# Ten constant matmuls ahead of the weight products, and a re-ordered last graph, in a graph-attention kernel

**Trace summary.** How to read it: one execution, slowest core, us unless ns; L and a number is a source line. 1 busy time by engine, 2 the same in 40 slices (tenths; PEclk the granted TensorE clock), 3 DMA queues, 4 the chain that set the end, 5 groups by cost and what they waited for, 6 DMA issues and landing times.

```text
span 1435.4 us, 17617 instructions
## 1 busy us (share of the span) xinstructions
PE 1417.0 (99%) x6240; PEld 1173.3 (82%) x6240; DVE 842.1 (59%) x1633; ACT 487.2 (34%) x920; POOL 554.3 (39%) x518
## 2 busy tenths in 40 slices
PE   8999999999999999999999999999999999999996
PEld 6888888888888888888888888888888888888885
DVE  5456655556556556556566556565565565565546
ACT  5332333323433323433323433324333234333232
POOL 1113344423344323444333444233443233443335
PEclk9999999999999999999999999999999999999998
DMA  7124432344332344323344323444323443333332
GB/s 281 49 74 147 138 104 81 124 138 146 123 98 95 124 144 146 117 84 108 130 146 146 105 73 125 136 146 132 94 92 124 142 146 117 92 102 127 118 118 88
DMA packets 82721, 173.02 MB, mean 121 GB/s; under 512 B 10640, under 2 KB 10640, under 8 KB 78608
## 3 DMA queue, kind: packets, MB, share of 16 engines
q1 hardware_dynamic: 82704, 172.80, 37.9%
HBM read 105.64 MB, written 33.55 MB: 97 GB/s over the span
## 4 chain that ended last, share of the span: by engine, by line
PE 94%; DVE 1%; SPq 1%; issue 1%; DMA 1%; POOL 0%; ACT 0%; POOLq 0%; DVEq 0%
PE bank L222 23%; PE bank L223 23%; PE bank L224 23%; PE bank L248 8%; PE bank L249 8%; PE bank L250 8%; SPq L154 1%; PE bank L259 1%; PE bank L260 1%; PE bank L261 1%; DMA adj_raw<-in_adj 0%; DVE blocks L440 0%; POOL y L612 0%; DMA blocks<-in_wkT 0%; DVE stats L469 0%
## 5 line engine op out<-in xcount | busy, mean ns | idle before, releaser
L574 POOL TENSOR_TENSOR y<-y,bo_bc 128x512 f32<-128x512 f32 x128 | 162.1, 1298 | 678.2 <-DMA y<-in_x 678.2
L321 ACT ACTIVATE probs<-bank,neg_max 128x512 f32<-128x512 f32 x128 | 87.6, 685 | 525.0 <-DVE neg_max L435 525.0
L222 PE MATMUL bank<-m_vo_hi,x_t_hi 128*128 128x512 f32 x512 | 199.4, 389 | 0.0
L222 PE MATMUL bank<-x_t_hi,m_qk_hi 128*128 128x512 f32 x512 | 199.4, 389 | 0.0
L224 PE MATMUL bank<-m_vo_hi,x_t_lo 128*128 128x512 f32 x512 | 199.4, 389 | 0.0
L223 PE MATMUL bank<-x_t_lo,q_t_hi 128*128 128x512 f32 x512 | 199.4, 389 | 0.0
L223 PE MATMUL bank<-m_vo_lo,x_t_hi 128*128 128x512 f32 x512 | 199.4, 389 | 0.0
L224 PE MATMUL bank<-x_t_hi,q_t_lo 128*128 128x512 f32 x512 | 199.4, 389 | 0.0
L222 PE MATMUL bank<-x_t_hi,q_t_hi 128*128 128x512 f32 x512 | 199.4, 389 | 0.0
L224 PE MATMUL bank<-x_t_hi,m_qk_lo 128*128 128x512 f32 x512 | 199.4, 389 | 0.0
L223 PE MATMUL bank<-x_t_lo,m_qk_hi 128*128 128x512 f32 x512 | 199.4, 389 | 0.0
(11 more groups left out here) (73 smaller groups left out, 2059.8 us busy)
## 6 DMA issues: line engine op xcount, KB each, us to landing
x_t_raw<-in_xT SPq DMA_DIRECT2D x32, 1024.0 KB, 8.3
adj_raw<-in_adj SPq DMA_DIRECT2D x32, 1024.0 KB, 5.6
y<-in_x SPq DMA_DIRECT2D x32, 1024.0 KB, 5.2
p_raw<-blocks SPq DMA_DIRECT2D x512, 64.0 KB, 2.0
out_y<-y SPq DMA_DIRECT2D x30, 1024.0 KB, 10.3
out_y<-y SPq DMA_DIRECT2D x8, 256.0 KB, 2.0
probs<-in_wqT SPq DMA_DIRECT2D x4, 256.0 KB, 3.8
blocks<-in_wkT SPq DMA_DIRECT2D x4, 256.0 KB, 4.1
```

What stands on the lines that cost most here:

```text
L222: pe.matmul(bank[:], a_hi[:, c, a_cols], b_hi[:, c, :], start=(c == 0), stop=False)
L574: pool.tensor_tensor(y[par][:, i, :], y[par][:, i, :], bo_bc[:], ALU.add).then_inc(resid_ready, 1)
```

**Old kernel.**

| | before |
|---|---|
| time, median of 3 runs | 1436.67 us (1436.63 to 1437.68) |
| the profiled execution: its time, its span | 1437.17 us, 1435.4 us |
| PE (TensorE matmul) busy | 1417.0 us, 99% |
| VectorE (DVE) busy | 842.1 us, 59% |
| GpSimd (POOL) busy | 554.3 us, 39% |
| ScalarE (ACT) busy | 487.2 us, 34% |
| waits of PE in all | 6.3 us, one wait, for `v_lo` |

**Computes.**

```python
Q = x @ Wq
K = x @ Wk
V = x @ Wv
sc = jnp.einsum('bld,bmd->blm', Q, K) * scale
mask = adj == 0
sc = jnp.where(mask, -jnp.inf, sc)
all_inf = jnp.all(mask, axis=-1, keepdims=True)
sc = jnp.where(all_inf, 0.0, sc)
w = jax.nn.softmax(sc, axis=-1)
out = jnp.einsum('blm,bmd->bld', w, V)
y = x + out @ Wo + bo
return layer_norm(y, gamma, beta)      # over the features, eps 1e-5
```

**Patch.** Four things. Ten matmuls on a tile of ones are put ahead of TensorE's first product; they write a bank that the first product overwrites. The first chunk of Wk is loaded by ScalarE's DMA queue. In each step of the weight products the four high x high matmuls come first and wait only for the high parts. In the last graph half of the 16 moves are issued by ScalarE, between its last two copies of `v`; VectorE does two of its four splits after the first output chunk and two after the second; and VectorE, not ScalarE and GpSimd, finishes the last two chunks instead of the last one.

```diff
@@ block.sync
-            def move_blocks(b, first=False):
+            def move_blocks(b, first=False, quadrants=range(S)):
...
-                for s in range(S):
+                for s in quadrants:
...
+                    if k == 0 and w == 1:
+                        continue
                     sp.dma_start(w_raw[w][:, c, :], w_src[w][P * c:P * c + P, :]).then_inc(w_loaded[k], 16)
...
-            move_blocks(B - 1)
+            move_blocks(B - 1, quadrants=sync_quadrants)
             for g in range(2):
                 for i in range(R):
-                    if g == 0 or i < R - 1:
+                    if g == 0 or i < R - by_vector:
                         sp.wait_ge(end_out, R * g + i + 1)
                     else:
-                        sp.wait_ge(end_chunk_out, 1)
+                        sp.wait_ge(end_chunk_out, i - (R - by_vector) + 1)
@@ block.tensor
+            pe.wait_ge(warm_ready, 1)
+            warm = x_t[1][0]
+            for _ in range(WARM):
+                pe.matmul(left[0][:], warm[:, 0, cols(0)], warm[:, 0, :], start=True, stop=True)
             for k in range(2):
                 (a_hi, a_lo), (b_hi, b_lo) = w_part[2 * k], w_part[2 * k + 1]
                 for c in range(C):
+                    pe.wait_ge(w_hi, 2 * (C * k + c + 1))
+                    for d in range(C):
+                        pe.matmul(banks[4 * k + d][:], a_hi[:, c, cols(d)], b_hi[:, c, :], start=(c == 0), stop=False)
                     pe.wait_ge(w_lo, 2 * (C * k + c + 1))
                     for d in range(C):
                         bank = banks[4 * k + d]
-                        pe.matmul(bank[:], a_hi[:, c, cols(d)], b_hi[:, c, :], start=(c == 0), stop=False)
                         pe.matmul(bank[:], a_hi[:, c, cols(d)], b_lo[:, c, :], start=False, stop=False)
                         done = pe.matmul(bank[:], a_lo[:, c, cols(d)], b_hi[:, c, :], start=False, stop=(c == C - 1))
@@ block.scalar
-            def high_pt(b, i, p_pair):
-                act.wait_ge(moved, MOVES * b + MOVES)
+            def high_pt(b, i, p_pair, last=False):
+                if last:
+                    act.wait_ge(moved, MOVES * b + END_MOVES)
+                    act.wait_ge(moved_scalar, END_MOVES)
+                else:
+                    act.wait_ge(moved, MOVES * b + MOVES)
...
+            act.dma_start(w_raw[1][:, 0, :], w_src[1][:P, :]).then_inc(first_loaded, 16)
             for k in range(2 * C):
-                act.wait_ge(w_loaded[k], 32)
+                if k == 0:
+                    act.wait_ge(w_loaded[0], 16)
+                    act.wait_ge(first_loaded, 16)
+                else:
+                    act.wait_ge(w_loaded[k], 32)
...
-            for m in late:
+            high_v(B - 1, 1, late[0], left)
+            act.wait_ge(turned, STEPS * B)
+            act.wait_ge(pt_lo, STEPS * (B - 1))
+            for s in scalar_quadrants:
+                for t in range(S):
+                    act.dma_start(p_raw[Q * s:Q * s + Q, t], blocks[Q * t:Q * t + Q, s]).then_inc(moved_scalar, 16)
+            for m in late[1:]:
                 high_v(B - 1, 1, m, left)
             for i in range(R):
-                high_pt(B - 1, i, q_t)
+                high_pt(B - 1, i, q_t, last=True)
...
-            for i in range(R - 1):
+            for i in range(R - by_vector):
                 end_normalise(1, i)
@@ block.vector
+            dve.memset(x_t[1][0][:, 0, :].bitcast(F32), 1.0).then_inc(warm_ready, 1)
...
             end_output(0, 0, left)
-            for i in range(R):
-                low_pt(B - 1, i, q_t)
-            for i in range(1, R):
-                end_output(0, i, left)
+            low_pt(B - 1, 0, q_t)
+            low_pt(B - 1, 1, q_t)
+            end_output(0, 1, left)
+            low_pt(B - 1, 2, q_t)
+            low_pt(B - 1, 3, q_t)
+            end_output(0, 2, left)
+            end_output(0, 3, left)
             inverse_sums(B - 1, 1)
             for i in range(R):
                 end_output(1, i, right)
-            last = y[1][:, R - 1, :]
-            dve.wait_ge(end_rstd, 2 * R)
-            dve.wait_ge(end_scaled, 2 * R)
-            dve.scalar_tensor_tensor(last, last, rstd[:, 1, R - 1:R], beta_bc[:],
-                                     ALU.mult, ALU.add).then_inc(end_chunk_out, 1)
+            for i in range(R - by_vector, R):
+                chunk = y[1][:, i, :]
+                dve.wait_ge(end_rstd, R + i + 1)
+                dve.wait_ge(end_scaled, R + i + 1)
+                dve.scalar_tensor_tensor(chunk, chunk, rstd[:, 1, i:i + 1], beta_bc[:],
+                                         ALU.mult, ALU.add).then_inc(end_chunk_out, 1)
@@ block.gpsimd
                 end_deviation(k // R, k % R)
-                end_shift((k - 1) // R, (k - 1) % R)
+                if k <= 2 * R - by_vector:
+                    end_shift((k - 1) // R, (k - 1) % R)
```

More of the change, by code:

```diff
@@ L79, in graph_attention @@
         w_loaded = [sem(f"w_loaded{k}") for k in range(2 * C)]
+        first_loaded = sem("first_loaded")
         ln_loaded = sem("ln_loaded")
@@ L123, in graph_attention @@
         const_ready = sem("const_ready")
+        warm_ready = sem("warm_ready")
+        moved_scalar = sem("moved_scalar")
         def flat(t):
@@ L133, in graph_attention @@
         early, late = range(C - 2), range(C - 2, C)
+        WARM = 10
+        sync_quadrants, scalar_quadrants = range(S // 2), range(S // 2, S)
+        END_MOVES = 16 * S * (S // 2)
+        by_vector = 2
         block = ctx.enter_context(nc.Block())
```

**Predicted.** The prediction took PE (TensorE) to bound the kernel, with the rest to be won in the tail behind its last work. Front 2.7 + tail 2.5 + last additions 0.6 - slowed splits 0.6 = 5.2 us, so 1431.5 us, range 1429.8 to 1433.8.

**Outcome.** Run time stayed within half a per cent, down by 0.29%.

| | before | after |
|---|---|---|
| time, median of 10 runs each | 1437.01 us (1436.63 to 1437.68) | 1432.55 us (1432.25 to 1434.49) |
| ratio, with its 95% interval | | 0.9971 (0.9962 to 0.9979) |
| span of the profiled execution | 1435.4 us | 1430.8 us |
| PE busy | 1417.0 us | 1419.1 us |
| first query product starts | 30.53 us | 28.82 us |

A forecast was written before the change was run, and what follows sets the result against it.

The forecast's parts named there:

- Time won before TensorE's first product reaches the end, because TensorE waits nowhere else.: Whole kernel: PE, busy 1417.0 of 1435.4 us, waits only once, 6.3 us at the start, so time won there reaches the end.
- The constant matmuls bring the clock up, and the front wins 2.7 us.: Front: ten constant matmuls fill the wait, clock rises near 6.2, 96 products end near 27.8 instead of 30.5: 2.7 us won.
- real products start when the high parts are there, about 5.5: Front: constant matmuls run from about 1.3 to 5.6 us; real products start once the high parts are there, about 5.5.
- The moves on two queues let VectorE work without a gap, 2.5 us won in this stretch.: Tail: moves issued by about 1404.5, first output chunk slips to about 1406, VectorE then gapless to about 1428.1, not 1430.6.
- Two splits meet GpSimd's additions, 0.6 us off.: Tail: two splits now meet GpSimd's additions and may slow, so 0.6 us is taken off the gain.
- Two additions by VectorE at the end, 0.6 us won.: Very end: two additions at about 0.75 without GpSimd beside them replace waiting 0.44 and taking 1.74: 0.6 us won.
- The strongest way to the other side: ScalarE's moves take 1.2 us each, clock falls back before first product, VectorE's outputs 5 us later: 1439.6 us; slower 0.03.

**Why the prediction was right, and where it missed.**

The prediction named 1431.5 us, 5.2 us faster than 1436.67; measured were 1432.55, 4.46 faster than the 1437.01 of before in the same runs. The main cause of the outcome is that two stretches at the ends of the kernel became shorter: VectorE's wait for the block moves of the last graph, and the stretch at the start in which TensorE's products run at half speed. Each is shown by taking its part of the change away: with all sixteen moves on one queue again the kernel took 1435.61 us, 3.1 more, and without the constant matmuls 1435.12, 2.6 more. Against these stand the rest of the new front, which without the constant matmuls is 1.1 us slower than the old one (1435.12 against 1433.99 with only the last graph changed), and the splits between the output chunks, which cost 1.2 (1431.37 us with all four together). The finish of two chunks by VectorE brought 0.8 by the traces; no run takes it away alone. 3.1 + 2.6 - 1.1 - 1.2 + 0.8 makes 4.2, beside the 4.46 of the two medians and the 4.2 of their ratio. The terms of the last graph alone, 3.1 - 1.2 + 0.8, make 2.7, and the kernel with only that part changed gained 2.67.

Point by point:

- *Time won before TensorE's first product reaches the end, because TensorE waits nowhere else.* Right: the first query product came 1.71 us earlier, and so did the moves of the last graph, some 1370 us later.
- *The constant matmuls bring the clock up, and the front wins 2.7 us.* The mechanism was right, the size was not: 1.71. The step that failed is "real products start when the high parts are there, about 5.5". In the changed kernel they started at 6.93, because ScalarE's table load of 1.28 us ran at 4.43, after the weights had landed, in place of 0.74. The change had given ScalarE two waits ahead of its first operation, and the table load stood behind one of them. With both loads on one semaphore and a single wait the table load ran at 1.20, the first product came at 5.89, and the kernel took 1431.81 us, 0.74 less. That leaves 0.3 us of the miss: the first query product came at 28.12 there, where the prediction had 27.8. It is again the start. The high parts were there at 5.32, but the ten constant matmuls, begun at 1.46 and not at 1.3, held TensorE until 5.89 and not 5.6; from the first product to the first query product 22.23 us passed, and 22.3 were reckoned. In the changed kernel the products were fast from the first one on, which gave 0.4 of the 1.4 us of late start back.
- *The moves on two queues let VectorE work without a gap, 2.5 us won in this stretch.* Right, and a little more than that: the first split came 2.95 us earlier, counted from the start of the moves, since the delay of the last copy of v held up the first output chunk by 1.1 us (7.02 us after the start of the moves instead of 5.91) and not by 1.6.
- *Two splits meet GpSimd's additions, 0.6 us off.* The mechanism was right, the price was nearly twice that: the second pair took 2.38 us instead of 1.28, and with all four splits together the kernel took 1431.37 us, 1.2 less. The Trainium skill bears on this in "SBUF — State Buffer", section "SBUF: two separate sides": when VectorE's operation has two inputs in SBUF and GpSimd's reads SBUF, whichever starts first has the shared ports for its whole length, and the other is blocked. The traces agree: the split that started 0.13 us after GpSimd's addition of 1.36 us took 1.77 us in place of 0.68, and ended 0.54 us after the end of the addition.
- *Two additions by VectorE at the end, 0.6 us won.* They took 1.40 us in place of 0.44 of waiting and 1.74 of an addition beside GpSimd: 0.78.
- *The strongest way to the other side*, moves at 1.2 us each from ScalarE and a clock that falls back before the first product, did not come in its first half: eight moves took 5.09 us there, 0.64 each. (Its terms, 5 us later and 2.7 not won, add up to 1439.2 and not to the 1439.6 that it named.) Its second half may have come in single executions: two of ten took 1.8 us more than the rest. The one trace of such a late execution, of the kernel with all moves on one queue, shows ten slow constant matmuls, a pause of 0.72 us and then ten slow products.

The errors went in both directions: the front and the splits cost about 1.5 us more than reckoned, the tail's other terms brought 0.8 more. That the total came within 0.8 us of the forecast owes something to this luck.

What stays open: what decides in which executions the constant matmuls fail, and whether the late executions of the changed kernel are such ones. With a pause of 0.72 us after them the products were slow in one trace, with one of 0.70 fast in another, and with fourteen matmuls and no pause none of seven executions was late, which is too few to tell.

**What to carry to other kernels.**

Constant matmuls during the first load pay where TensorE bounds the whole kernel (2.6 us here), but look at what the first real product then waits for: a second wait ahead of ScalarE's first operation put its table load, 1.28 us, on the path. The issue of a chain of small transfers can be shared with a second queue, if the second engine's own work can wait for it: 10.28 us became 5.2 here, and 3.1 us of the kernel's time were won. Before operations of VectorE are moved between others, see what GpSimd does at that time: moving two splits behind an output chunk cost 1.2 us, and with all four together the kernel took 1431.37 us.

**What the runs showed of the hardware.**

- ScalarE's table load ran at 0.74 or 1.20 us where one wait stood ahead of the first operation, and between 4.15 and 4.43 in the five traces where two did.
- TensorE's products of 512 columns start either 0.43 or 0.23 us apart, near the lengths at its two levels of 1.2 and 2.4 GHz. The level is read from these distances: the granted clock that the profile gives for this stretch is 1.00 in every trace. The clock rose after different amounts of the same work: in the kernel before after twelve products; in the changed kernel by the last of the ten constant matmuls, whose sum of 4.40 us is 0.23 shorter than the 4.63 of ten slow ones; with one wait ahead of ScalarE's first operation only after ten of them and three products; with all moves on one queue after ten of them, a pause and ten products. The Trainium skill, in "TensorE: Matmul & The Clock Gate", section "What's actually happening", calls the number of slow matmuls variable from run to run, with 6, 11 or 14 in one kernel. These traces agree: with the same ten constant ones at the head nine, thirteen and twenty matmuls were slow.
- A VectorE operation with two inputs in SBUF that met GpSimd's addition lasted until that was over and its own work done: the last addition of the kernel before took 1.74 us beside it, and two of them took 1.40 without. The operations with one input in PSUM kept their 0.73 to 0.75 us throughout.
- Two engines issuing the same kind of move side by side took 5.18 and 5.09 us for eight each; one engine alone took 10.28 for sixteen. The second queue cost the first nothing that shows here.
